# A conditional-mix, attention, convolution and routed feed-forward kernel on one core: a re-ordered prologue, router products moved in the third step, and a split last pair

### What does this kernel compute?

```python
h = gelu(gelu(cond @ W0 + b0) @ W1 + b1)
att = softmax(h @ W2 + b2)                                   # 32 x 8
agg_w = einsum('bk,koi->boi', att, weight)                   # a 64 x 64 matrix per sequence
y = einsum('boi,bih->boh', agg_w, x) + (att @ bias_k)[:, :, None]
# attention within a sequence, 4 heads of 256; q, k, v are y times sign vectors with a mean magnitude
s = einsum('bthd,bshd->bhts', y * qb, y * kb) / 16
r = einsum('bhts,bshd->bthd', where(causal, sigmoid(4 * s), 0), y * vb)
x = x + r
c = grouped_conv1d(x, weight2, taps=9, groups=4) + ctx + bias
gate = top16_softmax(c @ Wq.T @ keys.T)                      # 64 experts
z = (c @ A.T).reshape(..., 64, 8) * gate[..., None]
out = x + z.reshape(..., 512) @ B.T * 2
```

### What was edited?

In the prologue `wk0` is loaded in two halves, the first ahead of x; `pm` comes after x. The four loads of A leave the head of ScalarE's queue and come after the Toeplitz matrix; the four loads of B come after the first regrouping; the third pair's x comes ahead of the stores of `agg_n`. The sum for the first weights is taken once over 128 partitions and copied in two blocks. TensorE's idle products are 5 instead of 8 at the start and more, or wider, later. In the third step the two small products of the router stand within y. The high and low parts of A and B are made in another order. The last pair's transposes, z parts and last output half are split in two. `attn_x` takes its twelve products in another order.

```diff
-WARM = 8
+WARM = 5
 # sync engine, prologue
             sp.dma_start(pp[:], pack_p).then_inc(pp_in, 16)
+            sp.dma_start(wk0[:, 0]..., pair_w[:, 0:S * NK]).then_inc(wk0_in, 16)
+            load_pair((0, 0))
             sp.dma_start(pm[:], pack_m).then_inc(pm_in, 16)
-            load_pair((0, 0))
-            sp.dma_start(wk0[:]..., pair_w).then_inc(wk0_in, 16)
+            sp.dma_start(wk0[:, 1]..., pair_w[:, S * NK:2 * S * NK]).then_inc(wk0_in, 16)
             load_pair((0, 1))
 # sync engine, step
                     agg_pair(1, wn_sb, wn_in)
+                    load_pair(nxt)
                     agg_store(1, agg_n)
 # ScalarE, prologue
-            a_load(0)
-            a_load(1)
-            a_load(2)
...
-            a_load(3)
...
             act.dma_start(toep_sb[:], toep).then_inc(toep_in, 16)
+            for i in range(PIECES):
+                a_load(i)
 # ScalarE, step
                 if is_first(a):
-                    a_high(0)
-                    a_high(1)
                     agg_out(0, 0)
                 if is_first(c):
                     regroup_second(c)
+                    for i in range(PIECES):
+                        b_load(i)
...
                     agg_out(1, 0)
-                    for i in range(PIECES):
-                        b_load(i)
                     agg_out(1, 1)
+                    a_high(0)
                 if is_first(c):
+                    a_high(1)
                     a_high(2)
                     a_high(3)
 # VectorE, the first pair's weights
+                nc.vector.reduce_sum(wkc[:, form], wk_prod[form], AX.X).then_inc(wkc_rdy, 1)
+                dve.wait_ge(wkc_rdy, form + 1)
                 for lo in (0, S):
-                    nc.vector.reduce_sum(dst[0][lo:lo + S, lo:lo + S], wk_prod[form][lo:lo + S],
-                                         AX.X).then_inc(done, 1)
+                    nc.vector.tensor_copy(dst[0][lo:lo + S, lo:lo + S], wkc[lo:lo + S, form]).then_inc(done, 1)
 # VectorE, step
+                if a is not None and f is None:
+                    bias_mask(a, 0)
+                    bias_mask(a, 1)
                 if a is not None:
                     y_out(a)
+                if is_second(f):
+                    b_low(1)
+                    b_low(2)
...
                 if is_second(a):
                     a_low(0)
-                    a_low(1)
...
                 if a is not None:
                     attn_out(a)
+                if is_second(a):
+                    a_low(1)
                 if is_first(f):
                     a_low(2)
                     a_low(3)
-                    b_low(0)
-                    b_low(1)
                 if f is not None:
                     final(f, 0)
+                if is_first(f):
+                    b_low(0)
 # TensorE, prologue
             nc.tensor.matmul(ps_y[1][:, 0:B], pp[:, cp["w1"]], h0[:], start=True, stop=True).then_inc(cond_mm, 1)
-            keep_warm(S)
+            keep_warm(P)
...
             keep_warm(2 * P)
+            keep_warm(2 * P)
             pe.wait_ge(cond_dve, 5)
...
+            keep_warm(P)
             pe.wait_ge(att_t_rdy, 1)
...
-            keep_warm(2 * P)
+            for _ in range(3):
+                keep_warm(2 * P)
 # TensorE, y_product(pair, routed=None); in the third step routed is the first pair
                     last.then_inc(y_mm, 1)
+                    if routed is not None and j == 0:
+                        query_turn(routed)
+                    if routed is not None and j == 1:
+                        route_product(routed)
 # TensorE, z_first
-                    if part == 0 and q == ROUTER_AT[0]:
-                        query_turn((0, 0))
-                    if part == 0 and q == ROUTER_AT[1]:
-                        route_product((0, 0))
 # TensorE, attn_x: order of (pass, head)
-                for h in range(H):
-                    for i, (w, m) in enumerate(...):
+                for h, i in ((0, 0), (0, 1), (2, 0), (2, 1), (0, 2), (1, 0), (1, 1), (1, 2),
+                             (2, 2), (3, 0), (3, 1), (3, 2)):
 # TensorE, the last pair: out_last, with turn_last, zt_high_last and zt_low_last split likewise
+                width = 512 // (j + 1)
+                for c in range(j + 1):
+                    bank = (ps_z[j], ps_c[0])[c][:, 0:width]
+                    cols = slice(j * 512 + c * width, j * 512 + (c + 1) * width)
+                    for k in range(NT):
+                        pe.wait_ge(zhi_rdy, n + 1 + k // 2)
+                        nc.tensor.matmul(bank, zt_hi[:, k, :], b_hi[:, k, cols], start=(k == 0), stop=False)
+                        nc.tensor.matmul(bank, zt_hi[:, k, :], b_lo[:, k, cols], start=False, stop=False)
+                    for k in range(NT):
+                        pe.wait_ge(zlo_rdy, n + k // 2)
+                        last = nc.tensor.matmul(bank, zt_lo[:, k, :], b_hi[:, k, cols],
+                                                start=False, stop=(k == NT - 1))
+                    last.then_inc(o_mm, 1)
```

More of the change, by code:

```diff
@@ L144, in adaln_attn_ffn_kernel @@
         r_sb = sb("r_sb", [P, H, HD])
+        wkc = sb("wkc", [P, 2, S])
         xg = sb("xg", [P, 2, G, XW])
@@ L184, in adaln_attn_ffn_kernel @@
         zeros = sem("zeros")
+        wkc_rdy = sem("wkc_rdy")
         wk0_in = sem("wk0_in")
@@ L349, in _ @@
             sp.dma_start(pp[:], pack_p).then_inc(pp_in, 16)
+            sp.dma_start(wk0[:, 0].rearrange("p s k -> p (s k)"), pair_w[:, 0:S * NK]).then_inc(wk0_in, 16)
+            load_pair((0, 0))
             sp.dma_start(pm[:], pack_m).then_inc(pm_in, 16)
-            load_pair((0, 0))
-            sp.dma_start(wk0[:].rearrange("p f s k -> p (f s k)"), pair_w).then_inc(wk0_in, 16)
+            sp.dma_start(wk0[:, 1].rearrange("p s k -> p (s k)"), pair_w[:, S * NK:2 * S * NK]).then_inc(wk0_in, 16)
             load_pair((0, 1))
@@ L384, in step @@
                     load_weights(nxt)
+                if nxt is not None and not is_first(c):
                     load_pair(nxt)
@@ L410, in _ @@
             step(None, None, (last, 1))
-            store((last, 1), 1)
+            for c in range(2):
+                sp.wait_ge(o_rdy, PAIRS * 2 + c)
+                sp.dma_start(out[(PAIRS - 1) * P:PAIRS * P, 512 + c * 256:768 + c * 256],
+                             o_sb[:, 1, c * 256:(c + 1) * 256]).then_inc(o_out[1], 16)
             sp.wait_ge(o_out[0], PAIRS * 16)
-            sp.wait_ge(o_out[1], PAIRS * 16)
+            sp.wait_ge(o_out[1], PAIRS * 16 + 16)
         @block.gpsimd
@@ L602, in zt_high, with zt_high_last @@
                                      ACT.Copy).then_inc(zhi_rdy, 1)
+            def zt_high_last(pair):
+                n = number(pair)
+                for k in range(2):
+                    act.wait_ge(t_mm, n + 1 + k)
+                    act.wait_ge(o_mm, n * 2)
+                    nc.scalar.activation(zt_hi[:, 2 * k:2 * k + 2].rearrange("p a b -> p (a b)"),
+                                         (ps_t, ps_s)[k][:, 0:2 * P], ACT.Copy).then_inc(zhi_rdy, 1)
             def conv_high(pair):
@@ L629, in step @@
                     agg_out(1, 0)
-                    for i in range(PIECES):
-                        b_load(i)
                     agg_out(1, 1)
+                    a_high(0)
                 if is_first(c):
+                    a_high(1)
                     a_high(2)
                     a_high(3)
-                if f is not None:
+                if is_last(f):
+                    zt_high_last(f)
+                elif f is not None:
                     zt_high(f)
@@ L846, in zt_low, with zt_low_last @@
                                         ALU.subtract).then_inc(zlo_rdy, 1)
+            def zt_low_last(pair):
+                n = number(pair)
+                for k in range(2):
+                    dve.wait_ge(zhi_rdy, n + 1 + k)
+                    dve.wait_ge(o_mm, n * 2)
+                    nc.vector.tensor_tensor(zt_lo[:, 2 * k:2 * k + 2], (ps_t, ps_s)[k][:, 0:2 * P]
+                                            .rearrange("p (a b) -> p a b", a=2),
+                                            zt_hi[:, 2 * k:2 * k + 2].bitcast(F32),
+                                            ALU.subtract).then_inc(zlo_rdy, 1)
             def attn_out(pair):
@@ L886, in step @@
                     residual(c)
+                if is_first(a):
+                    dve.wait_ge(const_step, 11)
+                    dve.wait_ge(bias0_rdy, 1)
+                if is_second(a):
+                    dve.wait_ge(bias_in[1], 16)
+                if a is not None and f is None:
+                    bias_mask(a, 0)
+                    bias_mask(a, 1)
                 if a is not None:
                     y_out(a)
+                if is_second(f):
+                    b_low(1)
+                    b_low(2)
                 if is_first(a):
+                    dve.wait_ge(wk0_in, 32)
```

(67 more changed lines are left out.)

### What does the profiler show before the change?

How to read it: one execution, slowest core, us unless ns; L and a number is a source line. 1 busy time by engine, 2 the same in 40 slices (tenths; PEclk the granted TensorE clock), 3 DMA queues, 4 the chain that set the end, 5 groups by cost and what they waited for, 6 DMA issues and landing times.

```text
span 372.6 us, 7900 instructions
## 1 busy us (share of the span) xinstructions
PE 352.9 (95%) x2805; PEld 321.0 (86%) x2805; DVE 228.2 (61%) x601; ACT 83.5 (22%) x165; POOL 112.3 (30%) x84
## 2 busy tenths in 40 slices
PE   7784999989999999999999999999999999999996
PEld 6673976978889999998989899998989899999884
DVE  3477568795556748475556657484656567483542
ACT  4230407030130304022121304021221304030210
POOL 3812042413424240422424241413324242401110
PEclk9596999999999999999999999999999999999999
DMA  8639341331514233141514243242515141402202
GB/s 311 266 96 330 88 111 17 122 64 64 115 51 124 41 110 74 70 114 70 120 42 133 30 131 60 75 101 73 118 44 143 45 129 34 97 16 75 41 28 84
DMA packets 34862, 35.91 MB, mean 96 GB/s; under 512 B 8440, under 2 KB 26912, under 8 KB 34848
## 3 DMA queue, kind: packets, MB, share of 16 engines
q1 hardware_dynamic: 32976, 30.68, 31.1%
q10 hardware_dynamic: 1872, 5.05, 3.7%
HBM read 17.73 MB, written 9.46 MB: 73 GB/s over the span
## 4 chain that ended last, share of the span: by engine, by line
PE 83%; DVE 7%; DMA 6%; issue 2%; SPq 1%; ACT 0%; DVEq 0%
PE ps_c L1063 15%; PE ps_z L1148 8%; PE ps_z L1153 8%; PE ps_z L1149 7%; PE ps_y L1007 7%; PE ps_z L1120 7%; PE ps_z L1121 7%; PE ps_z L1129 6%; PE ps_y L1046 6%; PE ps_s L1023 3%; DMA xg<-x_sb 3%; DMA wk<-in_pair_w 3%; PE ps_s L1034 2%; PE ps_z L1103 2%; PE ps_t L1137 2%
## 5 line engine op out<-in xcount | busy, mean ns | idle before, releaser
L484 POOL TENSOR_TENSOR c_lo<-c_sb,c_hi 128x1024 fp32r<-128x1024 f32 x15 | 37.0, 2465 | 136.7 <-ACT c_hi L608 136.7
L1063 PE MATMUL ps_c<-toep_sb,xg 128*128 128x128 f32 x512 | 65.4, 282 | 4.3 <-DMA xg<-x_sb 4.2
L1063 PEld LDWEIGHTS ps_c<-toep_sb,xg 128*128 128x128 f32 x512 | 61.2, 196 | 5.7 <-DMA xg<-x_sb 3.8
L470 POOL TENSOR_TENSOR kT<-yT,qk 128x512 f32<-128x512 f32 x32 | 32.7, 1042 | 98.7 <-DVE yT L734 98.7
L1120 PE MATMUL ps_z<-a_hi,c_hi 128*128 128x264 f32 x224 | 60.0, 300 | 0.0
L878 DVE TENSOR_TENSOR o_sb<-ps_z,x_sb 128x512 f32<-128x512 f32 x32 | 22.0, 691 | 58.2 <-PE ps_z L1153 58.2
L1121 PE MATMUL ps_z<-a_lo,c_hi 128*128 128x264 f32 x224 | 56.6, 284 | 0.0
L1148 PE MATMUL ps_z<-b_hi,zt_hi 128*128 128x512 f32 x120 | 47.9, 399 | 2.5 <-DVE b_lo L721 1.7
L1149 PE MATMUL ps_z<-b_lo,zt_hi 128*128 128x512 f32 x120 | 47.1, 392 | 0.0
L1121 PEld LDWEIGHTS ps_z<-a_lo,c_hi 128*128 128x128 f32 x224 | 42.3, 189 | 0.0
L1120 PEld LDWEIGHTS ps_z<-a_hi,c_hi 128*128 128x128 f32 x224 | 42.3, 189 | 0.1
(11 more groups left out here) (155 smaller groups left out, 551.6 us busy)
## 6 DMA issues: line engine op xcount, KB each, us to landing
x_sb<-in_x SPq DMA_DIRECT2D x16, 512.0 KB, 3.6
out<-o_sb SPq DMA_DIRECT2D x32, 256.0 KB, 2.1
xg<-x_sb SPq DMA_DIRECT2D x124, 64.5 KB, 2.5
a_raw<-in_a_t ACTq DMA_DIRECT2D x4, 528.0 KB, 7.3
b_raw<-in_b_t ACTq DMA_DIRECT2D x4, 512.0 KB, 8.1
bias_bc<-bias_d SPq DMA_DIRECT2D x15, 128.0 KB, 2.9
wk<-in_pair_w SPq DMA_DIRECT2D x1, 512.0 KB, 9.9
toep_sb<-in_toep ACTq DMA_DIRECT2D x1, 512.0 KB, 4.2
```

The costliest lines, as they stand in the source:

```text
L470: nc.gpsimd.tensor_tensor(kT[:, tiles], yT[:, tiles], qk[:, tiles].unsqueeze(2).to_broadcast([P, 4, P]), ALU.mult).then_inc(k_rdy, 1)
L484: nc.gpsimd.tensor_tensor(c_lo[:], c_sb[:], c_hi[:].bitcast(F32), ALU.subtract).then_inc(clo_rdy, 1)
L1063: last = nc.tensor.matmul(ps_c[j][:, g * P:(g + 1) * P], xg[:, j, g, k:k + M], toep_sb[:, g, k, :], start=(k == 0), stop=(k == 1))
```

### How long did it take before?

| what | before |
|---|---|
| time of the profiled execution | 374.31 us |
| its span in the trace | 372.6 us |
| TensorE busy (matmul) | 352.9 us, 95% |
| VectorE, ScalarE, GpSimd busy | 61%, 22%, 30% |
| mean granted TensorE clock | 0.977 |
| granted clock in 5 to 10, 10 to 15, 15 to 20, 20 to 25 us | 0.76, 0.50, 0.71, 1.00 |
| granted clock in 25 to 30, 30 to 35, 35 to 40, 40 to 45 us | 1.00, 0.65, 0.67, 1.00 |
| DMA in 5 to 10 us | 416 GB/s |
| whole-run median of a regrouping transfer (`xg`, sync queue), issue to landing | 2.5 us |
| last addition to the output (L878) | starts at 369.37 us, 0.69 us |

### What was predicted before the run?

With TensorE busy nearly all the time from about 45 us, two earlier transfers, wk0 and the regrouping, were taken to bind. Minus 4, 3, 0.8 and 0.6 summed to minus 8.4; 8 was taken off: 366.7 us, 363.5 to 370.5.

### What happened to the run time?

Slower: a run takes 0.7% more time than it did.

| | before | after |
|---|---|---|
| time, median of 5 runs each | 374.68 us (374.10 to 375.05) | 377.32 us (376.48 to 377.70) |
| ratio to before | | 1.007 (95%: 1.0055 to 1.0084) |
| span of the profiled execution (its own time) | 372.6 us (374.31) | 375.8 us (377.53) |
| mean granted clock, as the profile gives it | 0.977 | 0.986 |

The change makes the kernel 2.6 us slower.

A forecast was written before the change was run, and what follows sets the result against it.

The forecast's parts named there:

- minus 3 us: First step: with B's loads behind it, the regrouping takes about 3 instead of 6.87 us and the convolution gains up to 5.
- the next wait: Third step: its y waits for the third pair's weights, asked for 9.6 us after the residual, a distance that won't shrink.
- its way to the other side: Idle products hold y until 14.4, B's loads delay stores and weights by 6 us or more; near 377 us; slower: 0.03.
- minus 4 us: Prologue: wk0 lands earlier, idle products hold y until about 11.5, and y's end moves from 18.1 to about 14.2.
- The small gains: Router's earlier products and later low parts give about 0.8 us; the split end at the last pair about 0.6.

### Why was the prediction wrong?

The prediction said 366.7 us; the kernel takes 377.32, 1.007 of before.

**The main cause is the new place of B's loads.** The prediction counted minus 3 us for putting the four loads of B (2 MB) behind the regrouping of x1, because the regrouping, 6.87 us, would take about 3 without them. That much came true, but for one piece that took 5.2 us and stopped the convolution for 0.9: the convolution of the first pair starts 1.1 us earlier although its residual is 1.5 us later. What failed is the step after it, that the third pair's weights, asked for 9.6 us behind the residual, would be the next wait and that this distance would stay. The loads now lie over two small blocks of `wn_sb` that the sync queue copies right after the regrouping and that the second pair's m product (its attention times `wn_sb`) needs. The second block is 8.74 us on the chain and TensorE waits 4.1 us for it. TensorE is busy 2.08 us of the 5 from 35 to 40 us, the granted clock is 0.50 in the next 5, and half a convolution takes 3.01 instead of 1.78 us. Moved alone in the kernel before, B's loads cost 3.5 us (1.0093 of its time, 1.0062 to 1.0125), and with the loads put back alone the changed kernel took 1.0006 of the time before, instead of 1.007. So where minus 3 was counted, plus 2.4 to 3.5 was measured. Moved later still, behind the second pair's m product, they freed both transfers and delayed the weights of the third pair instead, 6.3 and 7.6 us instead of 2.0 for the two blocks of `wt_sb`, and the time was 1.0013.

The distance from the residual to the asking for these weights didn't stay either: it grew from 9.6 to 15.2 us, since the stores of `agg_n` that come first landed after 8.0 to 8.5 us instead of 3.0 to 3.8. This delay is hidden: the third pair's y came later still, at 51.14, and didn't wait for its weights.

The prediction did describe this as its way to the other side, with a chance of 0.03 for a slower kernel: idle products at the low clock hold y, B's loads delay the stores and the reading back by 6 us, and the time is near 377. The idle products did run at the low clock, and the reading back came 7.0 us later. That the time came to 377.32 is in part luck all the same: what held TensorE was `wn_sb`, which the prediction doesn't name, and y was held until 16.88, not 14.4.

The Trainium skill, DMA: Bandwidth & Descriptors, "Queues, rings and completion order", says that each DMA engine takes turns between the queues it has work for, packet by packet. The traces agree in so far as B's loads on ScalarE's queue slow the sync queue's copies without stopping them: with the loads behind the second pair's m product, the weights land after 5.6 to 7.6 us instead of 1.9 to 2.1.

**The first y gained nothing, where minus 4 us was counted; the residual behind it came 1.5 us later.** The step that failed is the time at which `att_rep` (the softmax result that the first pair's weights are made from) and the idle products are done; that `wk0` would come early enough held, as it isn't on the chain any more. Three things hold y back. `pm`, now the fourth load, lands late and VectorE's first sum with it starts at 7.47 instead of 6.41. x, now early, starts GpSimd's split of x early, and its 2.34 us subtraction lies over VectorE's subtraction in the softmax, which takes 2.13 us. With the GpSimd subtraction held back it took 0.22; the prediction had overlooked this altogether. And the three idle products ahead of y were taken to end near 11.5. That doesn't follow from the prediction's own rows: before, the one idle product starts at 10.75, and three of 1.2 us would end at 14.4, even three in the 2.86 us that they took at 13.6. They end at 17.09, since they come behind the late `att_rep`; the weights themselves were ready at 13.70. y starts at 16.88 instead of 14.37. Its length was foreseen: it starts at the low clock, the clock rises under it, and it takes 2.70 instead of 3.69 us, which gives back about 1 us. With one idle product instead of three, y started at 15.16, took 2.94 us and ended 1.5 us earlier, so the other two cost more than they gave; the kernel took 1.0062 of the time before (1.0032 to 1.0092), which doesn't settle what that is worth at the end. With B's loads at their old place in both, the old prologue with its loads gave 0.9964 and the new one 1.0006: 1.6 us, give or take 1.2 by the two intervals.

The Trainium skill, GPSIMD Engine Reference, "Specifications", says that GpSimd shares its way to SBUF with VectorE and contends with VectorE instructions that run in a mode using two ports or have two inputs in SBUF. The traces agree where they can show it: beside `x_lo`, GpSimd's subtraction, a bias mask with two inputs in SBUF took 2.14 instead of 0.22 us, while the product of `wk` with a PSUM tile took 0.69 us beside it in the kernels before and after. A subtraction with a scalar (2.13 instead of 0.22 us) and, where `x_lo` was held back, the copies into `wt_sb` (2.58 instead of 0.50 us) were held too; in which mode these ran no trace shows.

**The small gains were right in sign and, as a sum, in size.** The prediction counted 0.8 us for the router and the low parts and 0.6 for the split end. The end gives 0.8 (from the last z group to the end of the span 14.2 us before, 13.4 after). TensorE's wait for `b_lo` fell from 1.7 to 0.6, but that for the masked scores rose from 1.5 to 1.9 in all. With prologue and B's loads as before, the rest of the change gave 1.3 us (0.9964, 0.9946 to 0.9982, so 0.7 to 2.0), against 1.4 forecast. No run separates its parts.

**The sum** by the runs is about +2.4 to +3.5 for B's loads, +1.6 for the prologue and -1.3 for the rest, 2.7 to 3.8 us, beside 2.6 measured. The lower end is no check, as 2.4, 1.6 and -1.3 are the steps from one kernel to the next between before and after; only the 3.5, from the kernel before, is measured apart from them. What stays open is how much of the prologue's part is `pm`, how much the GpSimd collision and how much the idle products. Removing one of them let the next hold y, and the run that would put `pm` ahead wasn't tried, nor one with the eight idle products at the start put back alone.

### What carries over to other kernels?

When a large load is moved off one waiting transfer, list every small transfer that is asked for in the stretch it moves to, on any queue, and who waits for each: the load doesn't go away, it picks another victim. When data comes earlier, ask which engine starts work on it earlier, and what that work collides with. An idle product for the clock should be checked against the engine's next real product: in program order it is a wait, here 2.86 us for three. Check a granted clock against the durations of the same work at a known clock before resting on it.

### What did the runs show of the hardware that had not been expected?

- A 32 x 8 subtraction on VectorE took 2.13 us instead of 0.22 beside a 2.34 us subtraction on GpSimd, and ended 0.02 us after it (9.97 and 9.95): it was held until the other had ended, not slowed. The second bias mask of the third step, 64 x 64 with two inputs in SBUF, did the same, 2.14 instead of 0.22; the GpSimd subtraction and the mask, by the timeline of the kernel after:

```profile
55.16 2.35 POOL L486 TENSOR_TENSOR x_lo<-x_sb,x_hi 128x1024 fp32r<-128x1024 f32 x1
```

```profile
55.45 2.14 DVE L761 TENSOR_TENSOR bm<-mask_ts,bias_bc 64x64 f32<-64x64 f32 x1
```

- Two copies of 16 KB each from one SBUF tile to another, asked for beside 2 MB of loads, were 8.42 to 9.35 us on the chain in four kernels, about as long as, or longer than, B's own loads of 512 KB each (medians 7.0 to 8.6 us in these kernels). With B's loads asked for only behind the m product, that product started at 37.5, at most 3.8 us after the second copy was asked for.
- The profile's clock was 1.00 in the prologue of the changed kernel, while four products took 1.11 us there and 1.11 us at a granted 0.50 in the kernel before: the trace had no record of the clock ahead of 18.4 us. By the durations the clock was low until then.
